# SyncE's order of row maxima and stack loads in the second half of an attention turn

**Trace summary.** One profiled execution on the slowest core, in us unless ns is written; L12 is line 12 of the kernel. 1 busy time (PEld: TensorE's weight loads), 2 busy tenths in 40 slices (PEclk: granted clock), 3 DMA queues, 4 the chain that ended last, 5 costly groups with the idle time before them and its releaser, 6 DMA issues. The chain is left out here.

```text
span 1663.0 us, 23124 instructions
## 1 busy us (share of the span) xinstructions
PE 1405.4 (85%) x8000; PEld 1100.5 (66%) x8000; DVE 818.6 (49%) x1974; ACT 639.1 (38%) x1108; POOL 271.7 (16%) x362
## 2 busy tenths in 40 slices
PE   5373887969969699797878838999999999999997
PEld 4252665746647566475655526888888889797986
DVE  6555775757747677576454404232324241423232
ACT  3040543635536346363443315323424241414140
POOL 4251423214132141342000000000000000000000
PEclk9676897979979899798887867999999999999999
DMA  2003232232221322313232114010101010101000
GB/s 79 13 26 97 77 94 74 65 101 87 86 88 55 110 85 74 107 54 126 74 97 70 45 50 185 1 39 1 38 0 38 0 38 0 38 0 39 1 13 13
DMA packets 47518, 94.67 MB, mean 57 GB/s; under 512 B 4304, under 2 KB 26064, under 8 KB 47056
## 3 DMA queue, kind: packets, MB, share of 16 engines
q1 hardware_dynamic: 43984, 81.14, 15.1%
q0 software_dynamic: 3456, 12.58, 2.3%
HBM read 59.63 MB, written 33.55 MB: 56 GB/s over the span
## 5 line engine op out<-in xcount | busy, mean ns | idle before, releaser
L771 DVE TENSOR_REDUCE mxs<-bank 128x1 f32<-128x512 f32 (+2 forms) x384 | 183.5, 509 | 239.9 <-PE bank L964 235.7
L979 PE MATMUL bank<-qS,kS 98*128 98x512 f32 (+3 forms) x512 | 193.3, 422 | 97.1 <-DMA qS<-nmT 96.7
L568 ACT ACTIVATE pt<-bank 128x512 f32<-128x512 f32 x320 | 190.7, 598 | 212.8 <-PE bank L980 210.6
L963 PE MATMUL bank<-kS,qS 96*128 96x512 f32 (+3 forms) x512 | 197.6, 430 | 34.2 <-DMA kS<-k_dram 22.5
L979 PEld LDWEIGHTS bank<-qS,kS 98*128 98x128 f32 x512 | 110.8, 216 | 109.4 <-DMA qS<-nmT 95.6
L963 PEld LDWEIGHTS bank<-kS,qS 96*128 96x128 f32 x512 | 115.7, 226 | 38.1 <-DMA kS<-k_dram 22.9
L1247 ACT ACTIVATE exact<-bank 128x512 f32<-128x512 f32 x80 | 48.1, 601 | 202.4 <-PE bank L1446 199.4
L964 PE MATMUL bank<-mask_q,ident 128*128 128x128 bf16 x512 | 122.1, 248 | 0.0
L1345 DVE TENSOR_TENSOR h_l<-exact,h_h 128x512 fp32r<-128x512 f32 x80 | 55.1, 692 | 133.3 <-ACT h_h L1248 132.9
L980 PE MATMUL bank<-mask_k,ident 128*128 128x128 bf16 x512 | 120.7, 245 | 0.0
L1360 DVE SCALAR_TENSOR_TENSOR xr_sb<-bank,wts,xr_sb 128x192 f32<-128x192 f32 x128 | 47.5, 413 | 129.2 <-PE bank L1460 129.2
(11 more groups left out here) (220 smaller groups left out, 3039.0 us busy)
## 6 DMA issues: line engine op xcount, KB each, us to landing
qS<-q_dram SPq DMA_DIRECT2D x64, 256.0 KB
kS<-k_dram SPq DMA_DIRECT2D x64, 256.0 KB
q_dram<-qkT SPq DMA_DIRECT2D x32, 256.0 KB
x_sb<-in_x POOLq DMA_DIRECT2D x8, 512.0 KB, 4.7
x_dram<-u POOLq DMA_DIRECT2D x8, 512.0 KB, 8.8
xr_dram<-xc POOLq DMA_DIRECT2D x8, 512.0 KB, 9.3
k_dram<-sq SPq DMA_DIRECT2D x16, 256.0 KB, 4.9
k_dram<-hz SPq DMA_DIRECT2D x16, 256.0 KB, 3.5
```

Of the source, the lines that this page charges most:

```text
L568: activation(pt[:, k % PTS, :], st_bank[k % 2][:], ACT.Exp).then_inc(exp_done, 1)
L771: last = nc.vector.tensor_reduce(m[:, h * 4 + i:h * 4 + i + 1], t[:, c:c + w], AX.X, ALU.max)
L963: mm(t[:, c:c + w], qS[0:SR, s, h, i * P:(i + 1) * P], kS[0:SR, s, h, 0:w], start=True, stop=False)
L979: mm(t[:, c:c + w], kS[0:SR + 2, s, h, j * P:(j + 1) * P], qS[0:SR + 2, s, h, j * P:T], start=True, stop=False)
```

**Starting point.**

| what | value |
|---|---|
| median of three runs | 1673.11 us (1670.19 to 1676.66) |
| the profiled execution's own time | 1664.64 us |
| its span in the trace | 1663.0 us |
| PE busy | 1405.4 us, 85% of the span |
| DVE busy | 818.6 us, 49% |
| ACT busy | 639.1 us, 38% |
| POOL busy | 271.7 us, 16% |
| DMA traffic | 94.67 MB, mean 57 GB/s |
| PE's idle time ahead of `scores` (L979), released by the row maxima's DMA | 96.7 us, 17 times |

**Reference program.**

```python
q = _rms(heads(wq), qn_w)
k = _rms(heads(wk), kn_w)
v = heads(wv)
scores = jnp.einsum('bhqd,bhkd->bhqk', q, k) * HD ** (-0.5)
scores = jnp.where(causal[None, None], scores, -jnp.inf)
attn = jax.nn.softmax(scores, axis=-1)
ao = jnp.einsum('bhqk,bhkd->bhqd', attn, v)
```

**Modification.** SyncE's program alone is changed. In pairs 0 to 3 of a turn nothing moves. In pair 4 no stack is loaded any more; in pairs 5, 6 and 7 the stacks of the next batch's pairs 0, 1 and 2 follow the row maxima of pairs 6, 7 and of the next batch's pair 0; the stack of its pair 3 is issued last, behind that of its pair 2.

```diff
                             if p == 1 and tail is not None:
                                 load_residual(t, tail)
-                            if of_pair(att, nxt, p + 4) is not None:
+
+                            if p < NPAIR - 4 and of_pair(att, nxt, p + 4) is not None:
+                                stack(*of_pair(att, nxt, p + 4))
+                            if p > NPAIR - 4 and of_pair(att, nxt, p + 3) is not None:
+                                stack(*of_pair(att, nxt, p + 3))
+                            if p == NPAIR - 1 and of_pair(att, nxt, p + 4) is not None:
                                 stack(*of_pair(att, nxt, p + 4))
                             if p == 3 and tail is not None:
                                 store_xr(t, tail)
```

**Outcome.** Slower: a run takes 5.4% more time than it did.

The changed kernel takes 1760.77 us (median of four runs, 1759.86 to 1765.73) against 1671.65 us of the kernel before in the same comparison: a ratio of 1.0544, 95% interval 1.0498 to 1.059, slower by 89 us. The profiled execution of it took 1765.73 us, with a span of 1764.1 us against 1663.0, 101.1 us more. That is more than 89 us because the profiled execution is the slowest of the four of the changed kernel and the fastest of the four of the kernel before.

The account below looks back on a forecast made before the run. The prediction took TensorE to run in order almost without gaps, stopped by the landing of SyncE's transfers. About 4.3 us lost at eight batch boundaries make 34 us, giving 1707 us, range 1685 to 1730.

Parts of the forecast that it names:

- Direction and place: Whole kernel, through SyncE's loads at batch boundaries: slower by over 0.5% at chance 0.79, faster by over 0.5% at 0.10.
- The saving at the first stack: Pair 6's row maxima sent ahead of the next batch's first stack: TensorE gains only 1 to 2 us there.
- The second stack: Stack 1, now behind the row maxima of 578.03, just meets its need: 0 to 2 us lost, eating the gain.
- The third stack: Stack 2, now behind the row maxima of 588.19: kS lands near 597.5, about 5 us late for TensorE.
- 8 us from issue to landing: Time a kS load takes from issue: estimated 8 us, at most 9.2 us by one load in the trace.
- the load's rate: kS load of 256 KB on two of sixteen DMA engines at 49 GB/s: about 5.3 us of transfer.

**Why the prediction was right in kind and too small.**

**The cause.** A stack is the load of q and k (qS and kS) of one pair of heads, and at every batch boundary SyncE loads the first stacks of the next batch. The load of the third of them was issued behind a row-maxima transfer that depends on late work of the turn, in place of some 6 us ahead of it. From the issue of this kS load to its use 9.3 to 12.3 us passed, so TensorE stood still 5.4 to 11.0 us for it at each of eight boundaries, 69.9 us in all. With the third stack alone moved the kernel took 1752.44 us, 4.8% over the kernel before, of the 5.4% that the whole change cost.

**Direction and place: right.** The forecast was slower, 1707 us; measured were 1760.77 us. It said that TensorE runs in program order, that sending the row maxima ahead of the first stack saves little, that the second stack just meets its need and that the third is late. The traces bear this out, but for the second stack, which missed its need by 0.8 to 3.2 us.

**The saving at the first stack: right in the wait, not in the time.** The forecast gave 1 to 2 us a turn. From the end of the last product of the slot before to the first maxima scores (`scores_for_max`) behind the wait, the kernel before took 12.26 us and the changed kernel 10.36 us, as medians of seven boundaries. With the first stack alone moved the time was 0.9963 of before, an interval that reaches 1.0001: no gain was established.

**The second stack: about right in the wait, not in what follows it.** The forecast was 0 to 2 us, cancelling the saving. The waits for it add up to 14.9 us at seven boundaries, and the long wait ahead of it shrank from 79.2 to 67.9 us in all, so the two do nearly cancel in idle time. But at the boundary around 620 to 652 us the stretch ahead of this wait, between the maxima scores of two slots, grew from 11.4 to 14.7 us with a wait of 3.04 us in it, and in the next stretch the clock was low. With the first two stacks moved and the third put back the kernel was 1.9% slower than before, with only 7.4 us more idle time for these transfers.

**The third stack, the step that failed.** The prediction put "about 5 us late" on 8 us from issue to landing, an estimate beneath a bound of 9.2 us that one load in the trace of before gave. The eight loads of the third stack took 9.3 to 12.3 us from issue to use, 11.3 on average, and TensorE waited 8.7 us for them on average in place of 5: some 30 us more than forecast over eight boundaries. The trace of before already hinted at a longer case: row maxima issued at 564.78, right behind the kS load of 564.05, were used at 574.08, 10.0 us after that load's issue. The third load of the boundary shown, issued at 640.71, was used at 651.97, after 11.3 us; the two stacks ahead of it took 10.8 and 9.8 us. In its first microseconds the transfers moved 303 GB/s, and the load of the fourth stack left 2.5 us behind it, so it did not have the engines for itself; that this made the difference to 9.8 us is argued, not shown. The prediction had also taken 49 GB/s for the load's rate from one window; two windows inside the third wait show 35 and 49 GB/s. What made the rate vary stays open.

**The clock, a term left out.** The prediction's sum had only waiting time, and put what the matmuls lose behind a wait at nothing without a reason. The 8000 matmuls took 31.9 us longer in the profiled execution, some 30 us of it in the turns with attention, and the mean granted clock fell from 0.903 to 0.874; over all runs it was 0.888 to 0.903 before and 0.871 to 0.879 with the change. At the boundary shown, the kernel before went through the last five slots of the turn at a clock of 1.00 in 6.35 us; the changed one needed 16.36 us at 0.60, of which 8.77 us were the wait. Counted over the profiled executions: 73.0 us of idle time for these transfers, nearly all of it the third stack's 69.9 us, and 31.9 us of busy time, less 3.8 us by which the other idle time shrank, make the 101.1 us by which the two profiles differ; the medians differ by 89 us, so these terms are somewhat large for a usual execution. The forecast 34 us thus had the idle term at half its size and no term for the clock. The Trainium skill's "TensorE: Matmul & The Clock Gate", section "HAM oscillation — how this bites in real kernels", describes a kernel whose matmuls start at half clock after every wait for a DMA. The trace agrees at the waits for the first and the third stack: 0.50 was granted behind the wait that ended at 651.97 until 658, and behind each of these fifteen waits the first matmul took 0.79 or 0.80 us. It does not agree at every wait: behind four of the seven for the second stack the first matmul took 0.49 or 0.50 us, as at the full clock.

**Why a load is that long.** A kS load in one piece has an outer dimension of 2. In the waits for it the DMA share is 0.13 to 0.15 of sixteen engines, so about two work. Splitting each kS load into two transfers whose outer dimension is 32 took the landing of each to 3.7 us and the kernel before to 1599.59 us, 4.7% faster; the changed order then cost 22 us over the old one in place of 89. It is the shape and not the number of transfers: the qS load, 256 KB in one transfer with an outer dimension of 32, landed in 3.8 us. The Trainium skill's "DMA: Bandwidth & Descriptors", section "Why a DMA increments its semaphore by 16 and not by 1", says that the number of engines is the largest one up to 16 that divides the slowest dimension of source and destination. By it a slowest dimension of 2 gives two engines and one of 32 gives sixteen, and the shares of 0.13 before and 0.89 in a window after the split agree.

**What to carry to other kernels.**

A queue that is issued in program order has head starts in it: before a load is moved behind something that waits for late work, compare its time from issue to use with the time that is left until its reader comes. Take that time from the longest case in the trace, not from one load that had the engines nearly to itself, and count what the matmuls behind a new wait lose at the lower clock. Where a DMA share of about two sixteenths stands beside a long wait, look at the shape of the transfer: here it was worth more (4.7%) than its place in the queue (1.4% once the loads were short).

**What was not expected of the hardware.**

With the first two stacks moved and the third put back, a wait of some 3 us for the second stack, soon after the clock had come back, was followed by a fall of the clock from 0.96 to 0.50 for the next 6 us. In that run PE's busy time was 35.7 us longer than in the profile of before, at 7.4 us more idle time for the loads and row maxima. And the parts do not add up: moving the first two stacks cost 1.9%, moving the third alone 4.8%, moving all three 5.4%.

The time of an 8 KB transfer went with the load ahead of it: row maxima issued 0.73 us behind a kS load were used 9.3 us after their issue, and others, issued 5.6 us behind one, after 3.5 us. With the loads split and the order of before, TensorE's long wait for row maxima at a boundary went from between 8.79 and 12.35 us to between 4.72 and 6.47 us.
